# Moving the next image's loads ahead of the store in one DMA queue of a two-layer convolution kernel

## The chip, the cores and the metric

The kernel runs on one core of one Trainium2 chip. The metric is the device time of one execution in microseconds (us). TensorE (PE) multiplies matrices, VectorE (DVE) and ScalarE (ACT) work elementwise, GpSimd (POOL) computes one small difference, and SyncE (SP) issues every DMA transfer.

## The reference, cut to what matters

```python
x: (8, 64, 256, 256) float32
for each of two layers:
    n = group_norm(x)            # 32 groups of 2 channels, statistics over each image
    x = x + conv(n)
# layer 0: depthwise 3x3, then three 64x64 channel mixes (folded by the kernel into one 3x3 conv)
# layer 1: 3x3 conv of sign(n) with sign(w) * mean|w| per output channel
```

Layer 1 of an image needs the mean of the whole of that image's layer 0 output, and layer 0 needs the statistics of the whole input image.

## The kernel before, in words

An image is cut into 32 chunks of 8 rows; a chunk is 128 partitions x 1024 float32, 512 KB, and always moves as two DMAs of 64 partitions and 256 KB each. The tile `ring` holds a whole image in 32 places and five more, so while layer 1 of image b works through the places, layer 0 of image b+1 follows through the same places, six chunks (`LEAD`) behind. A place is used by image b, stored, and then loaded with image b+1. Besides that, the statistics of image b+2 are gathered: chunks 4 to 31 of it are loaded into a two-place tile `stats_x` and reduced by DVE (`stats_chunk`, line 704, BATCH_NORM_STATS2), while its first four chunks are read from the ring. The statistics of the last chunks gate layer 0 of the next image.

The outer loop over b runs six times with statistics (b from 0 to 5), once more without (b = 6), and then layer 1 of the last image runs alone. In every engine's program the work of b is a list of steps (a, u): layer 0 for chunk a of image b+1, layer 1 for chunk u of image b. HEAD holds the first steps, then comes a loop (`LOOP`, u from 16 to 27) of steps (u-6, u), then LAST: the rest up to u = 31, and six steps with a = 26 to 31 alone.

In step u DVE does this, in this order: `add_layer0` of chunk u-7 (line 842), `normalise` of chunk u-5 (line 835, reads ring chunks u-5 and u-4 of image b+1), `add_layer1` of chunk u-1 (lines 867, 870, 873; the last raises `y_rdy`, the sign that the chunk can be stored), `pack` (line 854), and `stats_chunk` of chunk u-7 of image b+2. `stats_chunk` of 25 to 31 are in the steps that have a = 26 to 29 alone.

SP has a list of its own, a turn for each u. SP carries out its instructions in order, so a wait holds up all that stands behind it. Three helpers issue transfers:

- `store_chunk(b, u-1)` (line 239) waits for `y_rdy` of chunk u-1 (line 232) and for the landed store of chunk u-3 (line 236).
- `load_stats(b+2, u-6)` (line 228) waits until DVE has reduced chunk u-8, whose place in `stats_x` it takes. It is in the turns from u = 12 on.
- `load_chunk(b+1, u-2, ...)` (line 219, waits on lines 213 and 216) waits until the store of chunk u-2 of image b has landed in memory, because it overwrites that place, and until the load of chunk u-4 has landed.

After turn 32 SP goes on, in this order: statistics of 27, load of 31, statistics of 28 and 29, loads of chunks 0 and 1 of image b+2, statistics of 30 and 31, loads of 2 to 4.

Of the kernel before, what the change touches and what calls it, by code (L numbers as in the profile page):

```python
# [20 lines left out]
LEAD = 6  # L21
# [22 lines left out]
def conv_preact(nc, x, att, gatt, pwT, dw, w1T, w1n, ident, same_group, members, out):  # L44
# [3 lines left out]
    NH = NC // 2  # L48
# [14 lines left out]
    def place(par, i):  # L63

        if isinstance(i, int) and i < HOME:
            return (par * HOME + i) * CE
        return (i + HOME) * CE
# [27 lines left out]
    with ExitStack() as ctx:  # L95
# [112 lines left out]
        def _(sp):  # L208
            def load_chunk(img, ch, freed=None):
                n = (img - 1) * NH + ch.half  # L210
                if not (isinstance(n, int) and n < 1):

                    sp.wait_ge(ld[ch.par], 32 * n)
                if freed is not None:

                    sp.wait_ge(stored[ch.par], 32 * freed)
                at = place(img % 2, ch.i)
                for r in range(2):
                    sp.dma_start(ring[64 * r:64 * r + 64, ds(at, CE)],  # L219
                                 xv[img, r, :, ds(ch.i * G, G), :]).then_inc(ld[ch.par], 16)  # L220

            def load_stats(img, ch):
                n = (img - 1) * NS + ch.i - RSTAT
                if not (isinstance(n, int) and n < 2):

                    sp.wait_ge(bn_done, n - 1)
                for r in range(2):
                    sp.dma_start(stats_x[64 * r:64 * r + 64, ch.par, :],  # L228
                                 x4[img, :, ds(2 * ch.i + r, 1), :]).then_inc(lds[ch.par], 16)

            def store_chunk(img, ch):
                sp.wait_ge(y_rdy, img * NC + ch.i + 1)
                n = img * NH + ch.half
                if not ch.at(0, 1):

                    sp.wait_ge(stored[ch.par], 32 * n)
                at = place(img % 2, ch.i)
                for r in range(2):
                    sp.dma_start(ov[img, r, :, ds(ch.i * G, G), :],
                                 ring[64 * r:64 * r + 64, ds(at, CE)]).then_inc(stored[ch.par], 16)  # L240
# [31 lines left out]
            def turn(b, u, stats):  # L272


                if u.back2 is not None and u.early:
                    load_chunk(b + 1, u.back2, b * NH + u.back2.half + 1)
                if u.back1 is not None:
                    store_chunk(b, u.back1)
                if stats and u.ahead is not None:
                    load_stats(b + 2, u.ahead)  # L280
                if u.back2 is not None and not u.early:
                    load_chunk(b + 1, u.back2, b * NH + u.back2.half + 1)

            class Around:
                def __init__(self, v, u):
                    static = isinstance(v, int)
                    self.early = static and u < 2 * LEAD
                    self.back1 = Chunk(v, u - 1) if not static or u >= 1 else None
                    self.back2 = Chunk(v, u - 2) if not static or u - 2 >= HOME else None
                    self.ahead = Chunk(v, u - 6) if not static or u - 6 >= RSTAT + 2 else None  # L290

            def image(b, stats):
                if stats:
                    load_stats(b + 2, Chunk(0, RSTAT))
                    load_stats(b + 2, Chunk(0, RSTAT + 1))
                for u in range(4 * LOOP[0]):
                    turn(b, Around(0, u), stats)
                with sp.Fori(*LOOP) as v:
                    for q in range(4):
                        turn(b, Around(v, q), stats)  # L300
                for u in range(4 * LOOP[1], NC + 1):
                    turn(b, Around(0, u), stats)
                if stats:
                    load_stats(b + 2, Chunk(0, 27))
                load_chunk(b + 1, Chunk(0, NC - 1), (b + 1) * NH)
                if stats:
                    load_stats(b + 2, Chunk(0, 28))
                    load_stats(b + 2, Chunk(0, 29))
                    load_chunk(b + 2, Chunk(0, 0))
                    load_chunk(b + 2, Chunk(0, 1))  # L310
                    load_stats(b + 2, Chunk(0, 30))
                    load_stats(b + 2, Chunk(0, 31))
                    for i in range(2, HOME):
                        load_chunk(b + 2, Chunk(0, i))
# [692 lines left out]
```

## Time and profile before

| | |
|---|---|
| median of 3 runs | 2403.74 us (2402.74 to 2404.7) |
| the profiled execution | 2402.74 us, span from first to last instruction 2400.0 us |
| PE, DVE, ACT, POOL busy | 85%, 66%, 52%, 30% of the span |
| mean granted TensorE clock | 0.953 |
| moved by DMA | 376.13 MB, mean 157 GB/s |

Busy means that an instruction of the engine is running. The span is the time from the first to the last instruction on the core. The granted clock is given as a share of full speed.

### The profile page before, as it was taken

The page shows a single profiled execution, that of the slowest core. Times are in us where ns is not written, and L with a number is a line of the kernel's source. Part 1 is how long each engine was busy: PE and PEld are TensorE (multiplying, and loading weights), DVE is VectorE, ACT ScalarE, POOL GpSimd, SP SyncE. Part 2 cuts the span into 40 slices and gives each one's busy share as a digit, 9 for nine tenths or more (in the row PEclk, how much of TensorE's full clock was granted, in tenths as well). Part 3 has the DMA queues.
Part 4 walks back from the last instruction along what each step waited for, and adds up shares of the span by engine and source line. Part 5 has one row for each costly group of instructions (what it writes and reads, how often), then busy time and mean ns, then how long its engine had stood idle before and what let it go on. Part 6 is the DMA issues. An engine that isn't in the chain of part 4 may idle for free.

```text
span 2400.0 us, 86993 instructions
## 1 busy us (share of the span) xinstructions
PE 2039.4 (85%) x35558; PEld 1525.3 (64%) x35558; DVE 1587.2 (66%) x2510; ACT 1257.9 (52%) x1353; POOL 725.9 (30%) x277
## 2 busy tenths in 40 slices
PE   0399988997789977998779988799778997799976
PEld 0399955775567754677547765577555785467843
DVE  4554556885578755886668765688657875576567
ACT  2244455663466534664456634566345653466544
POOL 0133323442134322442224422344223432244300
PEclk9999998998899998999989989899989998899999
DMA  9733225987369844799359982599737984455446
GB/s 203 160 86 82 71 63 151 220 215 165 87 173 223 217 114 124 196 220 222 78 134 221 223 202 60 147 223 220 169 78 181 223 215 99 124 142 143 113 107 173
DMA packets 310787, 376.13 MB, mean 157 GB/s; under 512 B 22880, under 2 KB 285152, under 8 KB 310496
## 3 DMA queue, kind: packets, MB, share of 16 engines
q1 hardware_dynamic: 310496, 372.01, 64.2%
q8 instruction: 211, 3.46, 0.6%
q14 instruction: 80, 0.66, 0.1%
HBM read 237.71 MB, written 134.22 MB: 155 GB/s over the span
## 4 chain that ended last, share of the span: by engine, by line
PE 70%; issue 8%; DVE 6%; SPq 6%; DMA 5%; ACT 5%; DVEq 0%; ACTq 0%
PE psA L536 60%; PE psB L536 10%; ACT xh L408 3%; DMA stats_x<-in_x 3%; SPq L250 3%; DVE ring L873 2%; SPq L219 1%; DMA out_y<-ring 1%; SPq L228 1%; DVE ring L842 1%; ACT rnd L429 1%; DVE xc L835 1%; DVE suma L867 1%; DVE pk L854 1%; DMA ring<-in_x 1%
## 5 line engine op out<-in xcount | busy, mean ns | idle before, releaser
L536 PE MATMUL psA<-xh,W 64*64 64x256 f16 (+1 forms) x19968 | 1612.7, 373 | 202.8 <-ACT xh L408 183.9
L536 PEld LDWEIGHTS psA<-xh,W 64*64 64x64 f16 x19968 | 999.9, 110 | 446.8 <-issue 243.2
L346 POOL TENSOR_TENSOR xl<-xc,xn 128x1024 f16<-128x1024 f32 (+2 forms) x264 | 723.2, 2741 | 1501.9 <-ACT xn L404 1501.9
L536 PE MATMUL psA<-xl,W 64*64 64x512 f16 (+1 forms) x9984 | 1062.0, 365 | 1.0 <-issue 1.0
L536 PEld LDWEIGHTS psA<-xl,W 64*64 64x64 f16 x9984 | 602.8, 108 | 115.5 <-issue 29.6
L842 DVE SCALAR_TENSOR_TENSOR ring<-psA,osc,ring 128x1024 f32<-128x1024 f32 (+1 forms) x256 | 328.4, 1283 | 500.5 <-PE psA L536 499.1
L536 PE MATMUL psB<-pk,W 64*64 64x512 f16 (+3 forms) x5568 | 587.0, 346 | 57.8 <-DVE pk L854 44.8
L408 ACT ACTIVATE xh<-xc 64x1024 f16<-64x1024 f32 (+1 forms) x528 | 543.0, 1031 | 9.3
L429 ACT ACTIVATE rnd<-psB,magic 128x512 f32<-128x512 f32 x256 | 175.9, 687 | 625.5 <-PE psB L536 624.1
L404 ACT ACTIVATE xn<-xc 128x1024 f16<-128x1024 f32 (+2 forms) x256 | 269.2, 1052 | 400.1 <-DVE xc L835 400.1
L536 PEld LDWEIGHTS psB<-pk,W 64*64 64x64 f16 x5568 | 296.7, 107 | 207.6 <-issue 120.3
L704 DVE BATCH_NORM_STATS2 bnt<-stats_x 128x6 f32<-128x512 f32 (+1 forms) x392 | 251.1, 682 | 111.7 <-DMA stats_x<-in_x 111.1
L420 ACT ACTIVATE sg<-ring,nmean 128x1024 f16 (+5 forms) x264 | 293.2, 1117 | 19.3 <-DVE nmean L821 19.2
L835 DVE TENSOR_SCALAR xc<-ring,mean,rstd 128x1024 f32 (+6 forms) x264 | 221.3, 841 | 35.4 <-issue 35.4
L873 DVE SCALAR_TENSOR_TENSOR ring<-suma,wmean,ring 128x512 f32 (+1 forms) x256 | 233.3, 911 | 0.0
L867 DVE SCALAR_TENSOR_TENSOR suma<-rnd,psB 128x512 f32<-128x512 int16 x256 | 174.6, 682 | 64.7 <-ACT rnd L429 64.2
L870 DVE SCALAR_TENSOR_TENSOR ring<-rnd,wmean,ring 128x512 int16 (+1 forms) x256 | 190.8, 745 | 0.0
L854 DVE SCALAR_TENSOR_TENSOR pk<-sg 128x520 f16<-128x520 f16 (+2 forms) x264 | 178.0, 677 | 7.6 <-ACT sg L420 7.5
L704 DVE BATCH_NORM_STATS2 bnt<-ring 128x6 f32<-128x512 f32 (+1 forms) x120 | 74.1, 679 | 44.6 <-DMA ring<-in_x 44.6
L505 PE MATMUL psS<-aggr,grp 128*128 128x8 f32 x16 | 3.3, 280 | 59.7 <-DVE aggr L789 59.7
L505 PEld LDWEIGHTS psS<-aggr,grp 128*128 128x128 f32 x16 | 2.6, 203 | 62.9 <-DVE aggr L789 59.9
L434 ACT ACTIVATE st<-st 128x1 f32<-128x1 f32 x8 | 1.6, 203 | 43.3 <-DVE st L801 43.2
(69 smaller groups left out, 97.3 us busy)
## 6 DMA issues: line engine op xcount, KB each, us to landing
out_y<-ring SPq DMA_DIRECT2D x512, 256.0 KB, 3.3
ring<-in_x SPq DMA_DIRECT2D x452, 256.0 KB, 4.6
stats_x<-in_x SPq DMA_DIRECT2D x392, 256.0 KB, 4.2
ring<-in_x SPq DMA_DIRECT2D x30, 512.0 KB, 14.2
pk<-in_w1T SPq DMA_DIRECT2D x2, 144.0 KB, 8.1
rnd<-in_w1n SPq DMA_DIRECT2D x2, 144.0 KB, 8.0
grp<-in_same_group SPq DMA_DIRECT2D x1, 64.0 KB, 6.3
dwt<-in_dw SPq DMA_DIRECT2D x2, 2.2 KB, 5.8
```

Of the source, the lines that this page charges most:

```text
L346: ins = nc.gpsimd.tensor_tensor(xl[:, slot:slot + rows, 1:W + 1], xc[:, k:k + rows], xn[:, k:k + rows], ALU.subtract)
L404: nc.scalar.activation(xn[:, k0:k1], xc[:, k0:k1], ACT.Copy).then_inc(xn_rdy, 1)
L408: ins = nc.scalar.activation(xh[o0:o1, slot:slot + rows, 1:W + 1], xc[i0:i1, k:k + rows], ACT.Copy)
L420: ins = nc.scalar.activation(sg[:, k:k + rows, 1:W + 1], ring[:, ds(at, rows * W)], ACT.Sign, bias=nmean1[:, 0:1])
L429: nc.scalar.activation(rnd[:, ch.par], psB[:, ch.par], ACT.Identity, bias=magic[:, 0:1], scale=1.0 / PACK).then_inc(rnd_rdy, 1)
L536: mm = pe.matmul(bank[out0:out0 + C, c0:c1], weights[src0:src0 + C, :], src[src0:src0 + C, slot:slot + rows, width[0]:width[0] + width[1]] ...
L704: ins = nc.vector.bn_stats(bnt[:, ds(2 * s + g, 1), :].rearrange("p a s -> p (a s)"), src[:, 512 * g:512 * g + 512])
L835: ins = nc.vector.tensor_scalar(xc[:, k:k + rows], ring[:, ds(at, rows * W)], mean0[:, 0:1], rstd0[:, 0:1], ALU.subtract, ALU.mult)
L842: nc.vector.scalar_tensor_tensor(out=here, in0=psA[:, ch.par, :], scalar=osc[:, 0:1], in1=here, op0=ALU.mult, op1=ALU.add, accum_out=acc[: ...
L854: ins = nc.vector.scalar_tensor_tensor(out=pk[:, slot:slot + rows], in0=sg[:, k:k + rows, HW:PW], scalar=PACK, in1=sg[:, k:k + rows, 0:HPW ...
L867: nc.vector.scalar_tensor_tensor(out=suma[:], in0=sumb, scalar=-PACK, in1=psB[:, ch.par, 0:G * HW].rearrange("p (s w) -> p s w", s=G), op0 ...
L873: nc.vector.scalar_tensor_tensor(out=here[:, :, 0:HW], in0=suma[:], scalar=wmean[:, 0:1], in1=here[:, :, 0:HW], op0=ALU.mult, op1=ALU.add) ...
```

## The change

In the turns from u = 12 on, the order store, statistics, load becomes load, statistics, store. The turns before u = 12 had the load first already, and no statistics; they stay as they are. No transfer, no wait and no other engine's program is changed. After turn 32 SP's program is as it was.

```diff
             def turn(b, u, stats):
-                if u.back2 is not None and u.early:
+                if u.back2 is not None:
                     load_chunk(b + 1, u.back2, b * NH + u.back2.half + 1)
+                if stats and u.ahead is not None:
+                    load_stats(b + 2, u.ahead)
                 if u.back1 is not None:
                     store_chunk(b, u.back1)
-                if stats and u.ahead is not None:
-                    load_stats(b + 2, u.ahead)
-                if u.back2 is not None and not u.early:
-                    load_chunk(b + 1, u.back2, b * NH + u.back2.half + 1)

             class Around:
                 def __init__(self, v, u):
                     static = isinstance(v, int)
-                    self.early = static and u < 2 * LEAD
```

## Rows read from the trace of the kernel before

**Rows 1.** The page: the chain that ended last, by line.

```profile
PE psA L536 60%; PE psB L536 10%; ACT xh L408 3%; DMA stats_x<-in_x 3%; SPq L250 3%; DVE ring L873 2%; SPq L219 1%; DMA out_y<-ring 1%; SPq L228 1%; DVE ring L842 1%; ACT rnd L429 1%; DVE xc L835 1%; DVE suma L867 1%; DVE pk L854 1%; DMA ring<-in_x 1%
```

**Rows 2.** Stretches: loop, tail (b = 2); loop (b = 6). Columns as in the first row.

```profile
core 0: us, PE busy (x) PEld busy (x) DVE busy (x) ACT busy (x) POOL busy (x), PEclk, DMA share, GB/s
974.00:1109.00 135.00, 135.00 (x2630) 105.48 (x2622) 110.18 (x170) 89.81 (x94) 60.05 (x19) 1.00 0.91 219
1109.00:1149.00 40.00, 28.42 (x480) 22.34 (x475) 23.89 (x36) 13.37 (x13) 8.53 (x4) 0.91 0.97 219
2108.00:2237.00 129.00, 129.00 (x2515) 99.92 (x2511) 82.65 (x126) 85.03 (x89) 57.18 (x18) 1.00 0.59 147
```

**Rows 3.** DVE's waits, first in the loop, then in the tail of b = 2.

```profile
DVE ring L842 <- PE psA L536: 24.3, 19, 1.6
...
DVE bnt L704 <- DMA stats_x<-in_x: 1.3, 4, 0.5
```

```profile
DVE bnt L704 <- DMA stats_x<-in_x: 16.0, 5, 5.9
```

**Rows 4.** SP's issues in order of time, b = 2, turns 12 to 14.

```profile
972.25 1.42 SPq L228 DMA_DIRECT2D stats_x<-in_x  x2
973.95 1.50 SPq L219 DMA_DIRECT2D ring<-in_x  x2
...
984.47 1.52 SPq L239 DMA_DIRECT2D out_y<-ring  x2
986.23 1.37 SPq L228 DMA_DIRECT2D stats_x<-in_x  x2
987.88 1.49 SPq L219 DMA_DIRECT2D ring<-in_x  x2
991.63 1.52 SPq L239 DMA_DIRECT2D out_y<-ring  x2
```

**Rows 5.** SP's issues in turns 8 to 11 of b = 2.

```profile
935.83 1.52 SPq L239 DMA_DIRECT2D out_y<-ring  x2
939.96 1.50 SPq L219 DMA_DIRECT2D ring<-in_x  x2
941.78 1.52 SPq L239 DMA_DIRECT2D out_y<-ring  x2
946.38 1.51 SPq L219 DMA_DIRECT2D ring<-in_x  x2
949.85 1.53 SPq L239 DMA_DIRECT2D out_y<-ring  x2
954.12 1.53 SPq L219 DMA_DIRECT2D ring<-in_x  x2
955.96 1.52 SPq L239 DMA_DIRECT2D out_y<-ring  x2
961.57 1.50 SPq L219 DMA_DIRECT2D ring<-in_x  x2
```

**Rows 6.** Stretches: one store alone; one turn's three transfers.

```profile
937.10:939.50 2.40, 2.37 (x36) 2.19 (x40) 1.69 (x3) 1.64 (x2) 1.16 (x1) 0.50 0.89 225
1050.50:1057.50 7.00, 7.00 (x139) 5.35 (x134) 5.57 (x10) 4.81 (x5) 3.10 (x2) 1.00 0.94 224
```

**Rows 7.** SP's issues in b = 6, without statistics, turns before 12.

```profile
2080.43 1.31 SPq L219 DMA_DIRECT2D ring<-in_x  x2
2081.84 1.31 SPq L239 DMA_DIRECT2D out_y<-ring  x2
2086.42 1.31 SPq L219 DMA_DIRECT2D ring<-in_x  x2
```

**Rows 8.** SP's issues at the end of b = 2, from turn 31.

```profile
1108.02 2.26 SPq L239 DMA_DIRECT2D out_y<-ring  x2
1110.53 1.26 SPq L228 DMA_DIRECT2D stats_x<-in_x  x2
1112.02 1.50 SPq L219 DMA_DIRECT2D ring<-in_x  x2
1115.16 1.51 SPq L239 DMA_DIRECT2D out_y<-ring  x2
1116.92 2.12 SPq L228 DMA_DIRECT2D stats_x<-in_x  x2
1119.32 1.50 SPq L219 DMA_DIRECT2D ring<-in_x  x2
1121.06 1.18 SPq L228 DMA_DIRECT2D stats_x<-in_x  x2
```

**Rows 9.** The chain that ended last, b = 2: its step through the last statistics load.

```profile
1134.59 6.59 DMA stats_x<-in_x
```

**Rows 10.** Stretches around one pause of PE, columns as in rows 2.

```profile
914.00:917.00 3.00, 1.05 (x14) 0.62 (x15) 3.00 (x5) 2.51 (x3) 0.00 (x0) 0.96 0.01 3
917.00:920.00 3.00, 2.85 (x15) 1.15 (x13) 2.81 (x5) 2.57 (x3) 1.47 (x1) 0.50 0.69 175
```

**Rows 11.** SP's issues in b = 1: the load of turn 12.

```profile
689.91 1.51 SPq L219 DMA_DIRECT2D ring<-in_x  x2
```

## The prediction

> **What bounds the kernel now.** I read the page first, then busy time by stretch, then the waits of DVE, then SP's issues one by one, because the change touches nothing but their order. The chain that ended last is matmul for 70% (line 536 on two tiles), and its largest parts that are no compute engine are DMAs and SP's issues (lines 219 and 228) [rows 1]. The stretches tell where these stand. In the loop of b = 2 PE is busy for 135.00 of 135.00 us, so it sets the pace; the DMA engines are nearly full beside it, 0.91 at 219 GB/s [rows 2]. In the tail after turn 31 PE is busy for only 28.42 of 40.00 us, while DMA is at 0.97: there the transfers are the bound. DVE's waits say the same: in the loop it waits 1.3 us in all for a statistics load, in the tail 16.0 us in five waits [rows 3]. The chain goes through the last half of the load of statistics chunk 30, issued at 1134.59 and landed 6.59 us later, at 1141.18 [rows 9]; layer 0 of the next image hangs on it.
>
> So an image has a PE-paced loop, whose turn takes (1119.32 - 973.95) / 20 = 7.27 us on average from the load of turn 12 to that of turn 32 [rows 4, 8], and then a tail paced by DMA. DMA capacity is short in both. The question is what the new order does to SP's own rhythm.
>
> **What the change does, step by step.** It removes and adds nothing; per turn it moves six DMA issues (two each of load, statistics, store) in SP's queue, in turns 12 to 32 of each of seven values of b. Before, a turn begins with the store as soon as its chunk is ready, the statistics and the load follow without a wait (984.47, 986.23, 987.88), and the load's condition, the landed store of the chunk before, was met long ago, as that store was issued a whole turn earlier [rows 4]. So all three are in flight together and SP is then idle until 991.63. After, the turn begins with the load of chunk u-2, and that needs the store of u-2, which was the very last thing issued in the turn before. SP stands at this wait until that store has landed; behind it stand the statistics load and the next store. Two other waits change nothing: the statistics load needs the reduction of chunk u-8, which DVE finished about a turn earlier, and the load of u-4 landed before the store in question.
>
> **The length of the new cycle.** From one load's issue to the next there is now a closed circle: load, statistics and store issued, all three moved, the landing of the last one, the next load. The turns before 12 already have this shape with a single store or with two transfers. A store alone: issued at 935.83, the load behind it at 939.96, 4.13 us [rows 5]; of these its data take 2.40 x 0.89 = 2.14 us of full DMA [rows 6], so 4.13 - 2.14 = 2.0 us is latency at the two ends, during which DMA is idle. Load and store together: 939.96 to 946.38, 6.42 us [rows 5], which is 2.0 + 2 x 2.2; without statistics it is 2080.43 to 2086.42, 5.99 us [rows 7]. So a store issued behind a load waits for that load's data. The three transfers of one turn take 7.00 x 0.94 = 6.6 us of full DMA [rows 6]. The new cycle is then 2.0 + 6.6 = 8.6 us, longer than PE's 7.27. From turn 12 on SP falls behind, the next loads and statistics with it, and DVE's statistics wait, at 1.3 us in the loop now, becomes the throttle.
>
> The page "DMA: Bandwidth & Descriptors" of the Trainium skill gives, in "Anatomy of one DMA", a fixed cost of about 2.0 us per DMA, most of it completion, plus the bytes at 436 GB/s; the fixed part agrees with the 2.0 us here, the rate does not agree with 225 GB/s at a share of 0.89 [rows 6]. By the page's rate 512 KB would take 1.2 us, the cycle would fall below 7.27 us, and the outcome would be the faster rival below.
>
> **Sum for one image.** New turn 12: the load of turn 11 is issued at 961.57 as before; the next follows one two-transfer cycle later, 6.42 or, as 954.12 to 961.57 shows, up to 7.45 us [rows 5], so between 968.0 and 969.0; I take 968.4. That is 5.5 us earlier than the 973.95 of before [rows 4], a head start. Turn 32 comes 20 cycles later: 968.4 + 20 x 8.6 = 1140.4, against 1119.32 before [rows 8]: 21.1 us late. From turn 32's load on, before, the last statistics landed 1141.18 - 1119.32 = 21.9 us later [rows 8, 9]. After, ten transfers pass in that time: load 30, statistics 26, store 31, statistics 27, load 31, statistics 28 and 29, loads 0 and 1, statistics 30; at 2.2 us each and 2.0 of latency that is 24.0, or 2.1 more. One image: 21.1 + 2.1 = 23.2 us. With the cycle P left open, an image's delay is 20 P - 148.8 us.
>
> The delay can't hide: the tail hangs on the statistics loads now, and DVE's 16.0 us of waiting there is waiting for just these [rows 3]. PE's slack in the tail is used up by the pauses that it gets in the loop instead.
>
> Six values of b have statistics: 6 x 23.2 = 139 us. For b = 6 the cycle is load and store, 5.99 to 6.42 us [rows 5, 7], below PE's pace in a loop whose DMA share is 0.59 [rows 2]: no cost, as the wait ends before the next chunk is ready; the loads come earlier, and nothing waits for them: 0. The first pass over image 0 and layer 1 of the last image have no such turns: 0. Total against the profiled execution's own 2402.74 (2400.0 of span and 2.7 around it): 2541.7; that execution was 1.0 below the median, so 2542.
>
> **Bounds of P.** From below: if a store did not wait for the data ahead of it, SP would issue the load and then the statistics in 1.74 + 1.65 us (1119.32 to 1121.06, and 986.23 to 987.88 for the next step) and the store would be landed 4.13 later: 7.5 us [rows 4, 5, 8]. From above: one of the two-transfer cycles took 7.45 us where its neighbour took 6.42 [rows 5]; if all turns met that, P is 7.45 + 2.2 = 9.65. I take 8.6, since the measured two-transfer cycle of 6.42 plus one more transfer of 2.2 gives 8.6 too.
>
> **Rivals.**
> - *No queueing* (chance 0.07): P = 7.5, delay per image 1.2 us, sum 7, time 2411. For it: nothing in the loop shows a store that is issued last. Against it: 6.42 and 5.99 us instead of the 5.97 (941.78 - 939.96 + 4.13) and less of a store that overtakes its load [rows 5, 7]. "Queues, rings and completion order" of the Trainium skill's page "DMA: Bandwidth & Descriptors" says that each DMA engine takes a ring's descriptors in order but that a later one may finish first; the trace agrees with the first half.
> - *Faster* (0.09): the circle closes within PE's pace, P at or below 7.27. Then loads and statistics run ahead of the store in each turn, and the tail starts with two transfers less to do (load 30 and statistics 26 ahead of store 31): 2 x 2.2 = 4.4 us per image, 26 in all, time 2377. It decides from P = 7.4 down. For it: the tail is bound by DMA. Against it: even the bound from below is 7.5.
> - *Longer stragglers* (0.14): P at 9.1 to 9.65 because landings are often late; at 9.65 an image loses 44 us, 265 in all, time 2668; at 9.1, 2602.
> - *The clock falls as well* (part of the main case): PE gets pauses of some 8.6 - 7.16 = 1.4 us per turn (a turn of the loop takes 991.63 - 984.47 = 7.16 us [rows 4]). Around a pause of about 2 us the granted clock fell from full to 0.50, 1.2 GHz, for some 3 us [rows 10], which costs about 1.5 us of work. PE would then need up to 8.9 us a turn and not 8.6: at most 0.3 x 120 turns = 36 us more, 2578.
>
> **Chances and range.** Main case, P between about 7.7 and 9.1: 0.70. Slower by over 0.2% (4.8 us, about what a measurement of this kernel can tell from no change) are the main case, the stragglers and about a third of no queueing: 0.86. Within 0.2%: 0.05. Faster: 0.09. The range 2430 to 2650 is P from 7.65 to 9.5; it leaves out the two lower rivals, 0.16, and the end of the upper one.
>
> **What would show it.** In turns 12 to 32 the loads follow each other at 8.6 us; before each SP waits about 3.7 us for an output transfer (8.6 less 4.9 of issuing), some 440 us in all; the loop's DMA share falls to about 0.76 and 183 GB/s; DVE waits for statistics in every turn of the loop and PE is idle for 1.4 us in each; the image period grows from 973.95 - 689.91 = 284 us [rows 4, 11] to 307; b = 6 keeps its time. It is wrong if the loads still come at 7.2 us, or if the loop stretches and the tail shrinks by as much.

## The result, and the profile after

The changed kernel takes 2566.59 us (median; 2558.51 to 2568.85, 4 runs) against 2404.22 us (2402.74 to 2407.35, 4 runs). The ratio is 1.0668, 95% interval 1.0642 to 1.0694: slower by 6.7%. Forecast were 2542 us and a range of 2430 to 2650. The profiled execution took 2559.91 us (span 2558.0), 157.2 more than the 2402.74 of before (span 2400.0). The predicted addition was 139.

The page after, its chain of work by line, which answers to [rows 1]:

```profile
PE psA L533 28%; DMA out_y<-ring 19%; SPq L219 7%; SPq L228 6%; DMA stats_x<-in_x 5%; SPq L239 4%; PE psB L533 4%; ACT xh L405 2%; SPq L250 2%; DVE ring L839 2%; DVE ring L870 1%; DVE xc L832 1%; DVE suma L864 1%; DVE bnt L701 1%; ACT rnd L426 1%
```

Matmul fell from 70% of the chain to 32%, and the output store, 1% before, is now 19%. The lines of compute engines are three lower than before, as the change took three lines out; line 228 is still the statistics load, 219 the chunk load, 239 the store.

SP's issues in order of time, changed kernel, b = 2, turns 12 and 13, and three turns of the inner loop; columns are start, duration, engine and line, operation, tiles, count:

```profile
1018.02 1.51 SPq L219 DMA_DIRECT2D ring<-in_x  x2
1019.77 1.20 SPq L228 DMA_DIRECT2D stats_x<-in_x  x2
1021.28 1.58 SPq L239 DMA_DIRECT2D out_y<-ring  x2
1026.20 1.51 SPq L219 DMA_DIRECT2D ring<-in_x  x2
1027.95 1.18 SPq L228 DMA_DIRECT2D stats_x<-in_x  x2
1029.44 1.58 SPq L239 DMA_DIRECT2D out_y<-ring  x2
1035.68 1.51 SPq L219 DMA_DIRECT2D ring<-in_x  x2
...
1105.89 1.49 SPq L219 DMA_DIRECT2D ring<-in_x  x2
1107.78 1.25 SPq L228 DMA_DIRECT2D stats_x<-in_x  x2
1109.58 1.60 SPq L239 DMA_DIRECT2D out_y<-ring  x2
1113.91 1.50 SPq L219 DMA_DIRECT2D ring<-in_x  x2
1115.81 1.25 SPq L228 DMA_DIRECT2D stats_x<-in_x  x2
1117.68 1.60 SPq L239 DMA_DIRECT2D out_y<-ring  x2
1122.30 1.54 SPq L219 DMA_DIRECT2D ring<-in_x  x2
...
1192.30 1.51 SPq L219 DMA_DIRECT2D ring<-in_x  x2
```

The pause is now in front of each load, where before it was in front of each store [rows 4]. From the load of turn 12 to that of turn 32 it is 1192.30 - 1018.02 = 174.3 us or 8.71 a turn; over the six values of b the mean is 8.67. SP's waits for output transfers add up:

```profile
SPq L216 <- DMA out_y<-ring: 292.6, 93, 4.7
SPq L219 <- DMA out_y<-ring: 263.8, 96, 4.4
```

The columns are total, times and longest. That is 556.4 us, and it was 60.5 and 47.2 on the same two lines before: 448.7 us more, where some 440 were forecast.

The stretches of b = 2, turns 12 to 32 and the tail, which answer to [rows 2]:

```profile
1018.00:1192.00 174.00, 154.68 (x2900) 108.16 (x2893) 120.63 (x182) 96.38 (x100) 63.90 (x21) 0.99 0.67 182
1192.00:1232.00 40.00, 25.42 (x362) 18.30 (x360) 22.31 (x37) 9.86 (x10) 6.39 (x3) 0.75 0.84 200
```

PE, busy for all of the loop before, is busy for 154.68 of 174.00 us, at a granted clock of 0.99, so the clock did not fall with the pauses of this loop; the DMA share went from 0.91 to 0.67. Nothing in this loop is full any more. DVE's and PE's waits in the stretch from 1018 to 1192, which answer to [rows 3]:

```profile
DVE bnt L701 <- DMA stats_x<-in_x: 49.6, 18, 4.8
...
PE psA L533 <- ACT xh L405: 19.3, 14, 2.8
```

DVE waits for statistics for 49.6 us, where in the loop before it waited 1.3. PE waits for ScalarE's copies, which wait for DVE (54.1 us in this stretch):

```profile
ACT xn L401 <- DVE xc L832: 54.1, 15, 4.9
```

### The profile page after: what moved, and what is told of

It reads as the page before. It is cut to its first block, busy times and chain, and to the rows that moved or that the text cites. A ratio compares the mean times of both kernels' runs of the same rounds, so it can differ in the third digit from the quotient of the medians.

```text
span 2558.0 us, 87020 instructions
## 1 busy us (share of the span) xinstructions
PE 2071.0 (81%) x35558; PEld 1486.2 (58%) x35558; DVE 1585.3 (62%) x2510; ACT 1266.7 (50%) x1353; POOL 729.2 (29%) x277
## 4 chain that ended last, share of the span: by engine, by line
PE 32%; DMA 25%; SPq 20%; issue 11%; DVE 7%; ACT 4%; DVEq 1%; ACTq 0%
PE psA L533 28%; DMA out_y<-ring 19%; SPq L219 7%; SPq L228 6%; DMA stats_x<-in_x 5%; SPq L239 4%; PE psB L533 4%; ACT xh L405 2%; SPq L250 2%; DVE ring L839 2%; DVE ring L870 1%; DVE xc L832 1%; DVE suma L864 1%; DVE bnt L701 1%; ACT rnd L426 1%
## 5 line engine op out<-in xcount | busy, mean ns | idle before, releaser
L533 PE MATMUL psA<-xh,W 64*64 64x512 f16 (+1 forms) x19968 | 1566.4, 376 | 331.5 <-ACT xh L405 312.1
L533 PEld LDWEIGHTS psA<-xh,W 64*64 64x64 f16 x19968 | 945.1, 110 | 572.5 <-issue 408.1
L533 PE MATMUL psA<-xl,W 64*64 64x512 f16 (+1 forms) x9984 | 1038.9, 368 | 0.2 <-issue 0.2
L533 PEld LDWEIGHTS psB<-pk,W 64*64 64x64 f16 x5568 | 309.5, 107 | 233.3 <-issue 120.7
```

What stands on the lines that cost most here:

```text
L533: mm = pe.matmul(bank[out0:out0 + C, c0:c1], weights[src0:src0 + C, :], src[src0:src0 + C, slot:slot + rows, width[0]:width[0] + width[1]] ...
```

## The experiments

All start from the changed kernel or the one before, and alter SP's program alone, unless said otherwise. The figures called cycle are the distance from one turn's load to the next; a mean over turns 12 to 32 is over the 20 cycles of all six values of b with statistics, and what is called the inner loop's mean is over the eight cycles from turn 19 to turn 27. It leaves out the first three of the loop's turns, 16 to 18, whose cycles are longer. Where a version was run once, the argument rests on the cycles in its profile; only for the last version is the time itself used, and its distance of 89.6 us is far beyond the 14.4 between the fastest and the slowest of 13 runs of the kernel before.

**Statistics after the store.** From the changed kernel:

```diff
                 if u.back2 is not None:
                     load_chunk(b + 1, u.back2, b * NH + u.back2.half + 1)
-                if stats and u.ahead is not None:
-                    load_stats(b + 2, u.ahead)
                 if u.back1 is not None:
                     store_chunk(b, u.back1)
+                if stats and u.ahead is not None:
+                    load_stats(b + 2, u.ahead)
```

> From turn 12 on the order is load, store, statistics: the load still stands first and still waits for the store of the turn before, but no statistics data stand between. Theory (a closed circle through the landing of the store, whose length is about 2.0 us of latency plus the data issued ahead of the store): the statistics are issued during the wait and their 2.2 us of data fill the latency, so the circle is at most about 6.8 us, shorter than PE's turn of 7.16; load 30 goes out about 7 us earlier than before and the tail is some 2.4 us shorter per image; 2385 to 2404 us, loads 7.2 us apart. Rival (any load that waits for the store just issued costs the turn its own length, whatever stands between): slower than before, 2480 us or more.

Measured: 2399.39 us (2394.76 to 2406.58, 10 runs) against 2404.82 (2398.19 to 2412.6, 13 runs); ratio 0.9977 [0.9961, 0.9992]. SP still waits for the store of the turn before in every turn; its waits for output transfers over the whole execution:

```profile
SPq L216 <- DMA out_y<-ring: 167.8, 93, 4.2
SPq L219 <- DMA out_y<-ring: 128.9, 94, 3.8
```

These are 187 waits, nearly the 189 of the changed kernel, and 296.7 us instead of 556.4, but they cost nothing. PE in the stretch from 975 to 1094 us is as full as before:

```profile
975.00:1094.00 119.00, 119.00 (x2308) 92.44 (x2299) 95.64 (x150) 78.97 (x83) 54.72 (x17) 1.00 0.87 221
```

So the new wait alone is not the loss. It is the length of the circle through it: without the statistics on it, it fits into PE's turn (the mean cycle is 7.26 us, as before). The rival fell.

**Only the statistics moved ahead of the store.** From the kernel before:

```diff
-                if u.back1 is not None:
-                    store_chunk(b, u.back1)
                 if stats and u.ahead is not None:
                     load_stats(b + 2, u.ahead)
+                if u.back1 is not None:
+                    store_chunk(b, u.back1)
                 if u.back2 is not None and not u.early:
                     load_chunk(b + 1, u.back2, b * NH + u.back2.half + 1)
```

> From turn 12 on the order is statistics, store, load: only the statistics are moved ahead of the store, and the load stays last. Theory: no circle, as the load's store was issued a turn earlier; the statistics go out in SP's idle time and the tail starts with one transfer of 2.2 us less per image, 13 us in all: about 2390 us. Rival (data ahead of the store delay the store and with it the rest): 2410 us or more.

Measured: 2384.41 us (2383.16 to 2385.95, 4 runs) against the same 2404.82; ratio 0.9917 [0.9899, 0.9936]. This is the fastest version, faster than both kernels, and the gain is somewhat larger than the 13 us expected. SP's issues at the end of b = 2, from turn 32 on:

```profile
1105.02 1.19 SPq L228 DMA_DIRECT2D stats_x<-in_x  x2
1107.97 1.58 SPq L239 DMA_DIRECT2D out_y<-ring  x2
1109.82 1.97 SPq L219 DMA_DIRECT2D ring<-in_x  x2
1112.05 1.18 SPq L228 DMA_DIRECT2D stats_x<-in_x  x2
```

and the statistics of chunk 30 in DVE, with the wait before it:

```profile
1132.27 1.29 DVE L704 BATCH_NORM_STATS2 bnt<-stats_x 128x6 f32<-128x512 f32 x2 [5.61 <-DMA stats_x<-in_x]
```

From the last store (1107.97) to this reduction it is 24.3 us. Before, it was 26.0, from 1115.16 [rows 8] to the landing at 1141.18 [rows 9] with DVE following at once. For this image that is 1.8 us, but it is the one with the smallest gain: over the six images, from the issue of the last store to the landing of statistics 30, the mean was 26.5 us before and is 23.9 here. That is 2.6 us per image and 15.6 in all, against 16.9 us between the two profiled spans (2400.0 and 2383.1) and 20 between the medians. So the shorter tail is nearly the whole gain, and more than the 2.2 us per image that one transfer was put at. The mean granted clock of the profiled runs is 0.965 here and was 0.953 before; what that gave was not taken apart.

**The order kept, the wait made harmless.** The load comes first as in the changed kernel, but one turn later. From the changed kernel:

```diff
-                    self.back2 = Chunk(v, u - 2) if not static or u - 2 >= HOME else None
+                    lag = 2 if static and u < 2 * LEAD else 3
+                    self.back2 = Chunk(v, u - lag) if not static or (u - lag >= HOME and u != 2 * LEAD) else None
...
+                load_chunk(b + 1, Chunk(0, NC - 2), b * NH + NH)
                 if stats:
                     load_stats(b + 2, Chunk(0, 27))
```

> The order of the changed kernel (load, statistics, store), but the load is that of chunk u-3, whose store was issued a turn earlier and has landed; load 30 follows after turn 32. The order is kept and the wait made harmless. Theory (the wait is the cause): loads 7.2 us apart, about 2390 us like statistics, store, load, since the stream of transfers is the same up to where a turn begins. Rival (the order in the queue itself, the store being last, is the cause): about 2560 us.

Measured: 2387.1 us (2385.29 to 2388.34, 4 runs), ratio 0.9928 [0.9909, 0.9947]. In a turn, load, statistics and store stand in the order of the changed kernel:

```profile
1055.32 1.52 SPq L219 DMA_DIRECT2D ring<-in_x  x2
1057.24 1.27 SPq L228 DMA_DIRECT2D stats_x<-in_x  x2
1060.36 1.59 SPq L239 DMA_DIRECT2D out_y<-ring  x2
1062.20 1.50 SPq L219 DMA_DIRECT2D ring<-in_x  x2
```

The load follows the store at once, 1062.20 after 1060.36, since the store that it needs is not this one but the one issued a turn earlier. The cycle is 6.9 us here (7.15 on mean in the inner loop), within PE's turn. With load, statistics and store in one and the same order, the kernel is 6.7% slower or 0.7% faster, by which store its load needs.

**Half of the statistics' data.** The changed kernel with 512 of 1024 columns loaded for images 2 to 7. The rest of each place in `stats_x` keeps the data of an earlier chunk, so the statistics are partly of old data.

```diff
+                cols = CE if isinstance(img, int) else CE // 2
                 for r in range(2):
-                    sp.dma_start(stats_x[64 * r:64 * r + 64, ch.par, :],
-                                 x4[img, :, ds(2 * ch.i + r, 1), :]).then_inc(lds[ch.par], 16)
+                    sp.dma_start(stats_x[64 * r:64 * r + 64, ch.par, 0:cols],
+                                 x4[img, :, ds(2 * ch.i + r, 1), 0:cols]).then_inc(lds[ch.par], 16)
```

> The changed kernel, but each statistics load of images 2 to 7 moves only the first half of its columns, 256 KB and not 512; the statistics are then computed partly from old data. The waits and the number of DMAs are as in the changed kernel. Theory (data queued ahead of the store lengthen the circle): the cycle of turns 12 to 32 falls from 8.7 by 1.1 to 7.6 us, and with the shorter tail the time is 2370 to 2420. Rival (the circle is issue and latency alone, no matter how much data): the cycle stays at 8.7 us and only the tail shortens, 2530 us or more.

Measured: 2472.0 us (one run). The cycle is 8.23 us, against 8.67, and in the inner loop 8.03, against 8.39. Neither figure: halving took 0.4 us off, not 1.1 and not nothing.

**A sixteenth of the statistics' data.** As above with 64 columns:

```diff
+                cols = CE if isinstance(img, int) else 64
```

> The changed kernel with each statistics load of images 2 to 7 cut to 64 of 1024 columns (two DMAs of 16 KB), the rest of the statistics read from old data. Halving them shortened the cycle of turns 12 to 32 only from 8.71 to 8.25 us. Theory 1 (the circle is latency 2.0 plus the data, but never shorter than issuing plus the lone store's 4.13): the cycle falls to 7.4 to 7.6 us. Theory 2 (the circle is the issuing of load and statistics, 3.3, the lone store's 4.13, and a surcharge for data ahead of the store of which the load gives a part): 7.8 to 7.9 us, on the straight line through 8.71 and 8.25. If it stays at 8.2, the data do not count at all.

Measured: 2461.47 us against 2399.6 (one run each). The cycle is 8.20 us, in the inner loop 8.04: as long as with half the data. SP's issues in the inner loop:

```profile
1063.48 1.50 SPq L219 DMA_DIRECT2D ring<-in_x  x2
1065.38 1.25 SPq L229 DMA_DIRECT2D stats_x<-in_x  x2
1067.18 1.60 SPq L240 DMA_DIRECT2D out_y<-ring  x2
1071.37 1.49 SPq L219 DMA_DIRECT2D ring<-in_x  x2
```

The figures of both theories missed: the cycle has a floor of 8.0 us, and from half of the statistics' data down it lies on that floor. It has two parts: 1067.18 - 1063.48 = 3.7 us until the store is issued, and 1071.37 - 1067.18 = 4.2 from there to the next load, close to the 4.13 of a store alone [rows 5]. The form of theory 1, the longer of two sums, is not refuted by this: its issuing term of 3.3 us was too small for the loop.

**One statistics DMA instead of two.** The changed kernel, where for images 2 to 7 only the first 64 partitions are loaded, and the others keep old data. Same bytes as with half the columns:

```diff
-                for r in range(2):
+                halves, inc = (2, 16) if isinstance(img, int) else (1, 32)
+                for r in range(halves):
                     sp.dma_start(stats_x[64 * r:64 * r + 64, ch.par, :],
-                                 x4[img, :, ds(2 * ch.i + r, 1), :]).then_inc(lds[ch.par], 16)
+                                 x4[img, :, ds(2 * ch.i + r, 1), :]).then_inc(lds[ch.par], inc)
```

> The changed kernel with each statistics load of images 2 to 7 made as one DMA of 64 partitions x 1024 columns, 256 KB, instead of two of 256 KB; the other 64 partitions keep old data. Same bytes as the halved statistics (8.25 us a cycle), but one DMA less to issue. Theory (issuing lies on the circle): 8.25 - 0.7 = about 7.6 us. Rival (the data alone set it): 8.25 us.

Measured: 2413.3 us (one run). The cycle is 7.73 us, against 8.23 for the same bytes in two DMAs; in the inner loop 7.48 against 8.03:

```profile
1079.57 1.50 SPq L219 DMA_DIRECT2D ring<-in_x  x2
1081.45 0.52 SPq L229 DMA_DIRECT2D stats_x<-in_x  x1
1082.52 1.53 SPq L240 DMA_DIRECT2D out_y<-ring  x2
1086.93 1.50 SPq L219 DMA_DIRECT2D ring<-in_x  x2
```

Load to store is now 2.95 us, and store to load 4.41. One issue less is worth 0.55 us a cycle (it was put at 0.7), where cutting the data from a half to a sixteenth was worth nothing. SP's own issuing lies on the circle.

**The new order in the loop alone.** From the kernel before; turns 16 to 27 have the new order, turns 12 to 15 and 28 to 32 keep the old one:

```diff
-                    self.early = static and u < 2 * LEAD
+                    self.early = not static or u < 2 * LEAD
```

with the statistics ahead of the store in turns 16 to 27 only.

> The new order only in the twelve turns of the inner loop (u from 16 to 27); turns 12 to 15 and 28 to 32 keep the order store, statistics, load. Theory (each turn with the closed circle costs its own excess, paid for every turn after the head start of one turn is used up): the loop's turns take 8.4 to 8.5 us, 12 of them are 15 us longer than PE's pace, less up to 5 of head start and up to 4 caught up in the tail: 6 to 12 us per image, 2440 to 2475 us. Rival (the loss arises where the loop meets the tail, in turns 28 to 32): within 1% of before.

Measured: 2489.24 us against 2399.6 (one run each), about 15 us per image, above the 6 to 12 expected: the eleven cycles from turn 16 to turn 27 took 8.65 us on mean, and 8.4 to 8.5 was put. SP's loads and their neighbours, b = 2, turn 27 to turn 32:

```profile
1121.01 1.84 SPq L219 DMA_DIRECT2D ring<-in_x  x2
...
1130.62 1.50 SPq L219 DMA_DIRECT2D ring<-in_x  x2
...
1161.08 1.49 SPq L219 DMA_DIRECT2D ring<-in_x  x2
```

From turn 28 (1130.62) to turn 32 (1161.08) the old order took 30.5 us or 7.6 a turn. It stops the loss but gives none of it back; the 4 us that I expected to be caught up were not. The rival, that the loss arises only where loop and tail meet, fell: twelve turns of the new order out of twenty-one bring more than half of the loss, 89.6 of 157.2 us.

## Why the prediction was right, and where it was not

**Where the bound was.** Right: PE paced the loop and DMA the tail, and SP was idle in each turn. With the new order it was SP that paced the loop, with DVE's wait for statistics as the place where the delay reaches the engines (49.6 us in b = 2). Two of the forecast signs were off: PE was to be idle for 1.4 us in every turn and was so for 19.3 us in 14 pauses, about 1.0 a turn, as it was still busy without a break for the first 45 us, which fits with the head start; and the loop's DMA share was to be 0.76 and was 0.67, though the 182 GB/s came as forecast (183). The same bytes took the DMA engines less time than before.

**The closed circle.** Right that the load waits for the store issued last, in each of turns 12 to 32, and that this makes the turn longer than PE's. Shown by the version in which the load is one turn late: same order, wait harmless, 2387.1 us. It was too coarse to lay it on the wait, which costs nothing when the statistics are not on the circle (2399.39 us).

**The length of the circle: the number right, the sum behind it not.** The prediction's step was "The new cycle is then 2.0 + 6.6 = 8.6 us", from the latency plus the data of all three transfers. Measured were 8.67 on average. But if that sum alone made the cycle, a cut of the statistics' data to a sixteenth should have brought the cycle to 2.0 + 4.4 and a little, about 6.5, or by the prediction's bound of issuing to 7.5; it stayed at 8.20. In the inner loop the floor is, on mean with a sixteenth of the data, 3.76 us to issue load and statistics and 4.28 from the store's issue to the next load, sum 8.04. The data add to this only with whole statistics, 8.39 - 8.04 = 0.35 us, and that is a wait of the store: from issue to landing it takes 4.39 us there and 4.04 with half or a sixteenth. So a store does wait for data ahead of it, but far less than their whole time; it fits that only what is left of them when it is issued counts. The prediction's own row says the same of two transfers: of the 6.42 us the store is issued after 1.82, and the other 4.60 are 0.5 more than the 4.13 of a store alone, not 2.2 more.

The two sums, 8.04 for issuing with one store's way to memory and 8.6 for data with latency, are near each other with whole statistics, which is why one that takes no account of issuing still came near. That its figure also met the mean is in part luck: it is 0.2 us above the 8.39 of the inner loop, and the mean of 8.67 is made up by longer cycles outside of it, which the sum does not have. Half-us stretches of one cycle of the changed kernel (the last two numbers are DMA share and GB/s), its first, its last and the pause after it:

```profile
1107.00:1107.50 0.50, 0.50 (x16) 0.33 (x12) 0.50 (x3) 0.00 (x0) 0.00 (x0) 1.00 0.44 43
...
1113.00:1113.50 0.50, 0.50 (x16) 0.35 (x12) 0.50 (x2) 0.00 (x1) 0.00 (x0) 1.00 0.34 115
1113.50:1114.00 0.50, 0.50 (x16) 0.36 (x12) 0.50 (x2) 0.00 (x0) 0.00 (x0) 1.00 0.00 0
1114.00:1114.50 0.50, 0.50 (x20) 0.40 (x15) 0.50 (x1) 0.00 (x0) 0.00 (x0) 1.00 0.00 0
1114.50:1115.00 0.50, 0.50 (x22) 0.44 (x15) 0.50 (x1) 0.00 (x0) 0.00 (x0) 1.00 0.00 0
1115.00:1115.50 0.50, 0.50 (x19) 0.49 (x14) 0.50 (x3) 0.00 (x0) 0.00 (x0) 1.00 0.16 39
```

The DMA engines work from about 1107.3 to 1113.3, 6.0 us and not 6.6, and are then idle for about 2.0. At 8.02 us this is one of the short cycles; over the 48 of the inner loop in six images the means are 6.4 at work and 2.0 idle. So the data of a cycle are somewhat cheaper than I put them.

**The rival that a store does not queue.** Its 7.5 us was mis-sized: its issuing part, 1.74 + 1.65 = 3.39, came from turns written out one by one, and in the loop of the changed kernel the same issues took 3.7. With that, its sum is 3.7 + 4.13 = 7.8, nearer to the floor of 8.04 than the main case is. As the prediction states it, that a store does not wait at all, the rival is still off by the 0.35 us.

**Cycles of 9 us and more.** The prediction gave longer stragglers as a rival of its own. They came, but mixed in: outside of the eight inner cycles (turns 12 to 19 and 27 to 32) the mean cycle was 8.85, inside 8.39. In the rows of turns 12 and 13 above, load to store takes 3.2 us in both, but the next load comes 4.9 and 6.2 us after the store. The DMA queues of the two stretches, the first from 1018 to 1063 us (turns 12 to 16), the second from 1072 to 1157 (turns 18 to 27):

```profile
q8 instruction: 7, 0.11, 1.1%
```

```profile
q8 instruction: 2, 0.03, 0.2%
```

Instructions are fetched seven times in the first 45 us and twice in the 85 of the second stretch, in its first cycle and its last. Counted over all six images, none of the 48 inner cycles has a fetch in it and each of the other 72 has at least one; 24 of these 72 are turns of the loop too, 16 to 18 and 27, and take 8.98 us on mean. That fits with late landings by a fetch on one of the DMA engines, but no run changed the fetches, and it stays a correlation.

**The sum for one image.** By term, for b = 2, with turn 8 of both kernels (939.96 and 989.88) laid on each other: the load of turn 12 was put at 968.4 and came at 1018.02 - 49.92 = 968.1. Twenty cycles were put at 172.0 and took 174.3. From turn 32 to the last half of the load of statistics 30 landed, 24.0 was put, and it took 26.0: the chain has it issued at 1210.12 and landed 8.22 later.

```profile
1210.12 8.22 DMA stats_x<-in_x
```

Together 27.2 us for this image, where 23.2 were put. (The last step of the sum, 2541.7 + 1.0, gives 2543 and not 2542.) Over all six, the load of turn 8 in b = 6 shows the sum:

```profile
2236.39 1.38 SPq L219 DMA_DIRECT2D ring<-in_x  x2
```

It was at 2080.43 [rows 7], so 156.0 us were lost by then, 26.0 per image. For b = 2 the terms undersized were the cycles, by 2.3 us, and the tail, by 2.0. Over all six images the twenty cycles took 173.4 us on mean, 1.4 above what was put, and the tail 25.7, 1.7 above it. For b = 6 and what follows, 0 was put; the spans differ by 2558.0 - 2400.0 = 158.0, so it is 158.0 - 156.0 = 2.0.

**The faster rival.** It did not come by this order, but its reason was sound: what is moved ahead of the last store shortens a tail that DMA bounds. The version with statistics, store, load does it without a circle and is 0.8% faster than before. Nor would quicker data alone have brought the rival about: with a sixteenth of the statistics' data the cycle was still 8.20 us. The fixed part of "DMA: Bandwidth & Descriptors" of the Trainium skill, section "Anatomy of one DMA", about 2.0 us, is stated there for DMAs issued from GpSimd. It agrees with the 2.0 us for which the DMA engines are idle in each cycle here, where SP issues them.

**The clock.** PE's pauses in the loop (19.3 us in 14) left its granted clock at 0.99, so next to nothing was lost there, and of the up to 36 us that the prediction named for it none shows in the loop. In the 40 us after the loop it was 0.75, against 0.91 before; what that cost was not tried.

## What to carry to other kernels

In a queue that is carried out in order, look for each transfer at which earlier one it waits for, and at how many places back that one was issued. If it is the last one issued, the queue becomes a circle of all that is issued from one such wait to the next, plus the store's way to memory and back, and its length has to stay below the turn of the engine that sets the pace: here a circle of load and store fitted into PE's 7.2 us and was free, and one of three transfers, 8.7 us, cost 6.7%. Work out two sums for the circle and take the longer: the issue times of all DMAs on it plus one store's way to memory (8.04 us here), and the data of all of them plus the time in which the DMA engines are idle. Read the issue times in the part of the program that runs in the loop.

## What I had not expected of the hardware

- Issuing counted more than bytes: two statistics DMAs of 16 KB each cost the cycle as much as two of 128 KB (8.04 and 8.03 us in the inner loop), and one of 256 KB cost 0.55 us less than two of 128 KB.
- The same issues took SP longer inside its loop than in turns written out: load to store 3.7 us (1105.89 to 1109.58) against 3.2 (1026.20 to 1029.44).
